# A decoder layer with recurrence, attention and a dense mixture of eight experts: new block sizes, a woven order, and folded attention weights

### What does this kernel compute?

```python
# 1: recurrence; conv1d has 4 taps, the gates are block-diagonal 16x16 blocks
xn = layernorm(x);  xr, y = split(xn @ W_xy.T)
xc = causal_conv1d(xr)
gate_x, gate_a = sigmoid(blockdiag(xc, ig_w) + ig_b), sigmoid(blockdiag(xc, ag_w) + ag_b)
log_a = -8 * gate_a * softplus(a_param);  a = exp(log_a)
h = scan(a, xc * gate_x * sqrt(-expm1(2 * log_a)))          # along the 64 tokens
x = x + (gelu(y) * h) @ W_resid.T
# 2: attention over 64 context rows (no projection) and 64 new rows of each sequence
xn = layernorm(x)
q, k, v = xn @ wq.T, [ctx; xn @ wk.T], [ctx; xn @ wv.T]
x = x + softmax(q @ k.T / 16) @ v @ wo.T
# 3: eight experts, all computed for every token, weighted by a "golden zone" router
xn = layernorm(x);  weights = golden(sigmoid(xn @ Wr / temperature))    # 8 per token
x = x + sum_e weights[e] * ((silu(xn @ Wg[e]) * (xn @ Wu[e])) @ Wd[e])
```

### What was edited?

The whole program is new. The parts that the prediction speaks of:

- Blocks have 2, 4, 4, 4 and 2 tiles of 128 tokens, so the first and the last have 256 tokens. The input of the first block is loaded tile by tile.
- The hardware loop is gone: 40 expert steps (8 experts times 5 blocks) are written out in one static order. Steps of block 0 start as soon as its layers are done and are woven between the layers of the later blocks; experts 0 to 5 are loaded twice, first for the early blocks and again for the later ones.
- Attention is folded. A product of the weights (Wq with Wk, Wo with Wv) is computed once on TensorE; the scores are taken of the normalized input itself against `Wq'·ctx` and `Wq'Wk·x`, and the values are `Wo·ctx` and `WoWv·x`, so queries and output projection are gone and two products of the context are new. All four are plain float32, not split, and the division of the attention's input and output is gone. The attention's product has 64 probability rows by 256 columns for each sequence, and the probabilities' transposes are halved.
- PSUM has fixed shares: four banks for the experts and the context's products, two for attention and the router, two for the recurrence (and for the experts' down product from step 8 on).
- Some work changes engine: squares go from GpSimd to ScalarE.

```diff
+TILES = (2, 4, 4, 4, 2)
+LOADS = ((0, (0,)), (1, (0,)), (2, (0,)), (3, (0, 1)), (4, (0, 1, 2)), (5, (0, 1, 2)),
+         (6, (0, 1, 2, 3, 4)), (7, (0, 1, 2, 3, 4)), (0, (1, 2, 3, 4)), (1, (1, 2, 3, 4)),
+         (2, (1, 2, 3, 4)), (3, (2, 3, 4)), (4, (3, 4)), (5, (3, 4)))
+STEPS = [(load, e, blk) for load, (e, blks) in enumerate(LOADS) for blk in blks]
...
-        pT = banks[0:2]
-        pA = banks[2:4]
-        pB = banks[4:6]
-        pS = banks[6:8]
+        pF = banks[0:4]
+        pS = banks[4:6]
+        pA = banks[6:8]
...
-                    split_product(pB[n][:], lambda k: w_q_hi[:, k, cols], lambda k: w_q_lo[:, k, cols],
-                                  lambda k: x2t_hi[:, k, :], lambda k: x2t_lo[:, k, :], q_done)
...
+            def fold(n):
+                lhs, rhs = ((w_k, w_q), (w_v, w_ot))[n]
+                for c in range(C):
+                    product(pF[n][:, D * c:D * c + D], lambda k: lhs[:, k, chunk(c)], lambda k: rhs[:, k, :],
+                            s_fold if c else None)
+            def k_context(b, n):
...
+                product(pF[2 + n][:, 0:WIDTH[b]], lambda k: w_q[:, k, chunk(n)],
+                        lambda k: ctx_in[:, k, 0:WIDTH[b]], kctx_done.sem)
+            def v_context(b, n):
...
+                for t in range(2 * n, 2 * n + 2):
+                    product(pF[n][:, D * (t % 2):D * (t % 2) + D], lambda k: ctx_in[:, k, chunk(t)],
+                            lambda k: w_ot[:, k, :], vctx_done.sem if t % 2 else None)
+            def k_new(b, n):
...
+                product(pS[n][:, 0:WIDTH[b]], lambda k: qk[:, k, chunk(n)],
+                        lambda k: x2t[:, k, 0:WIDTH[b]], knew_done.sem)
...
+            t1(0)
+            for c in range(2):
+                xr(0, c)
+            for c in range(2):
+                k_context(0, c)
...
+            fold(0)
+            fold(1)
...
+            t3(0)
+            router(0)
+            for c in range(2):
+                half_of_gate_up(0, c)
+            for c in range(2):
+                resid(1, c)
+            t1(2)
+            for c in range(2):
+                half_of_gate_up(1, c)
+            down(0)
+            for c in range(2):
+                xr(2, c)
...
```

More of the change, by code:

```diff
@@ L291, in _, with load_expert @@
[L291 to L300, removed]
+            def load_expert(load):
+                if load > 0:
+                    sp_eng.wait_ge(wlo_done.sem, wlo_done.at(load - 1, 3))
+                sp_eng.dma_start(w_raw[:], w_experts[LOADS[load][0]]).then_inc(s_landed, 16)
@@ L642, in _ @@
[L642 to L652 removed]
+                tiles = TILES[b]
@@ new lines, in _ @@
+            for c in range(2):
+                sigmoid(0, 1, c)
+            for c in range(2):
+                decay_of(0, c)
+            for c in range(2):
+                tanh_of(0, c)
+            for c in range(2):
+                square(0, c)
+            for c in range(2):
+                root(0, c)
+            for c in range(2):
+                gelu(0, c)
+            take_fold(1)
+            take_vctx(0, 0)
+            expert_hi(0)
+            for c in range(2):
+                take_t1(1, c)
@@ new lines, in _ @@
+            take_xr(1, 0)
+            for c in range(2):
+                take_t2(0, c)
+            for c in range(2):
+                take_knew(0, c)
+            take_xr(1, 1)
+            expert_hi(1)
+            take_kctx(1, 0)
+            exponentials(0)
+            for c in range(2):
+                sigmoid(1, 0, c)
+            take_kctx(1, 1)
+            take_vnew(0, 0)
+            take_tp(0)
+            for c in range(2):
+                sigmoid(1, 1, c)
+            for c in range(2):
+                decay_of(1, c)
@@ new lines, in _ @@
+            for c in range(2):
+                tanh_of(1, c)
+            for c in range(2):
+                square(1, c)
+            take_vctx(1, 0)
+            for c in range(2):
+                take_t3(0, c)
+            take_vctx(1, 1)
+            for c in range(2):
+                root(1, c)
+            for c in range(2):
+                gelu(1, c)
+            silu(0, 0)
+            route_tanh(0)
+            route_exponentials(0)
+            for c in range(2):
+                take_t1(2, c)
@@ new lines, in _ @@
+            exponentials(1)
+            take_vnew(1, 0)
+            for c in range(2):
+                tanh_of(2, c)
+            for c in range(2):
+                square(2, c)
+            take_tp(1)
+            take_vnew(1, 1)
+            expert_hi(3)
+            for c in range(2):
+                root(2, c)
+            gelu(2, 0)
+            for c in range(2):
+                take_kctx(2, c)
+            for c in range(2):
+                take_vctx(2, c)
+            gelu(2, 1)
@@ new lines, in _ @@
+            for c in range(2):
+                take_t3(1, c)
+            silu(3, 0)
+            round_h(3, 0)
+            expert_hi(4)
+            route_tanh(1)
+            for c in range(2):
+                take_t1(3, c)
+            silu(4, 0)
+            route_exponentials(1)
+            for c in range(2):
+                take_t2(2, c)
+            silu(4, 1)
+            for c in range(2):
+                take_knew(2, c)
+            round_h(4, 0)
+            take_xr(3, 0)
+            round_h(4, 1)
@@ new lines, in _ @@
+            take_xr(3, 1)
+            for c in range(2):
+                sigmoid(3, 0, c)
+            silu(5, 0)
+            exponentials(2)
+            take_vnew(2, 0)
+            round_h(5, 0)
+            sigmoid(3, 1, 0)
+            take_tp(2)
+            take_vnew(2, 1)
+            sigmoid(3, 1, 1)
+            for c in range(2):
+                decay_of(3, c)
+            for c in range(2):
+                tanh_of(3, c)
+            for c in range(2):
+                square(3, c)
@@ new lines, in _ @@
+            root(3, 0)
+            for c in range(2):
+                take_kctx(3, c)
+            for c in range(2):
+                take_vctx(3, c)
+            root(3, 1)
+            for c in range(2):
+                gelu(3, c)
+            for c in range(2):
+                silu(6, c)
+            for c in range(2):
+                take_t3(2, c)
+            for c in range(2):
+                round_h(6, c)
+            for c in range(2):
+                take_t1(4, c)
+            route_tanh(2)
@@ new lines, in _ @@
+            route_exponentials(2)
+            expert_hi(5)
+            for c in range(2):
+                take_t2(3, c)
+            for c in range(2):
+                take_xr(4, c)
+            for c in range(2):
+                silu(7, c)
+            for c in range(2):
+                take_knew(3, c)
+            for c in range(2):
+                round_h(7, c)
+            sigmoid(4, 0, 0)
+            exponentials(3)
+            take_vnew(3, 0)
+            sigmoid(4, 0, 1)
+            take_tp(3)
@@ new lines, in _ @@
+            take_vnew(3, 1)
+            for c in range(2):
+                sigmoid(4, 1, c)
+            for c in range(2):
+                decay_of(4, c)
+            expert_hi(6)
+            for c in range(2):
+                take_kctx(4, c)
+            take_vctx(4, 0)
+            for c in range(2):
+                tanh_of(4, c)
+            square(4, 0)
+            silu(8, 0)
+            square(4, 1)
+            for c in range(2):
+                root(4, c)
+            gelu(4, 0)
@@ new lines, in _ @@
+            for c in range(2):
+                take_t3(3, c)
+            gelu(4, 1)
+            for c in range(2):
+                silu(9, c)
+            round_h(8, 0)
+            for c in range(2):
+                round_h(9, c)
+            route_tanh(3)
+            for c in range(2):
+                silu(10, c)
+            for c in range(2):
+                round_h(10, c)
+            silu(11, 0)
+            round_h(11, 0)
+            route_exponentials(3)
+            for c in range(2):
+                take_t2(4, c)
@@ new lines, in _ @@
+            for c in range(2):
+                take_knew(4, c)
+            for c in range(2):
+                silu(12, c)
+            silu(13, 0)
+            for c in range(2):
+                round_h(12, c)
+            expert_hi(7)
+            round_h(13, 0)
+            silu(13, 1)
+            exponentials(4)
+            take_vnew(4, 0)
+            take_tp(4)
+            round_h(13, 1)
+            for c in range(2):
+                silu(14, c)
+            for c in range(2):
+                take_t3(4, c)
@@ new lines, in _ @@
+            for c in range(2):
+                round_h(14, c)
+            silu(15, 0)
+            route_tanh(4)
+            route_exponentials(4)
+            round_h(15, 0)
+            silu(16, 0)
+            silu(17, 0)
+            round_h(16, 0)
+            round_h(17, 0)
+            silu(17, 1)
+            expert_hi(8)
+            silu(18, 0)
+            round_h(17, 1)
```

(369 more changed lines are left out.)

1842 lines of the change are left out of this document (1011 added, 831 removed).

### What does the profiler show before the change?

One profiled execution on the slowest core, in us unless ns is written; L12 is line 12 of the kernel. 1 busy time (PEld: TensorE's weight loads), 2 busy tenths in 40 slices (PEclk: granted clock), 3 DMA queues, 4 the chain that ended last, 5 costly groups with the idle time before them and its releaser, 6 DMA issues.

```text
span 478.9 us, 6844 instructions
## 1 busy us (share of the span) xinstructions
PE 430.9 (90%) x2464; PEld 364.6 (76%) x2464; DVE 281.5 (59%) x609; ACT 205.5 (43%) x311; POOL 166.5 (35%) x130
## 2 busy tenths in 40 slices
PE   2677695979997998979989999999999999999996
PEld 1346273858876987868879888888989888888985
DVE  4869867889886687786773334343433334343433
ACT  2364380667667645426543242442333432432321
POOL 3171180144125003234434353272353434542322
PEclk9988787998999999997999999999999999999999
DMA  7602001100110230010001001010010010000022
GB/s 251 189 0 66 1 1 44 38 8 1 45 44 1 44 111 0 2 53 15 1 0 67 1 15 52 1 66 0 0 66 0 0 66 0 0 0 0 1 88 88
DMA packets 16725, 17.07 MB, mean 36 GB/s; under 512 B 9024, under 2 KB 15168, under 8 KB 16704
## 3 DMA queue, kind: packets, MB, share of 16 engines
q1 hardware_dynamic: 16128, 15.99, 10.3%
q10 hardware_dynamic: 576, 0.80, 0.5%
HBM read 14.70 MB, written 2.10 MB: 35 GB/s over the span
## 4 chain that ended last, share of the span: by engine, by line
PE 62%; DVE 22%; issue 6%; ACT 5%; POOL 2%; DMA 1%; POOLq 0%; DVEq 0%; ACTq 0%
PE bank L673 55%; PE bank L663 4%; DVE xn L990 4%; DVE xc L1013 3%; PE bank L684 2%; DVE stats L978 1%; POOL rstd L326 1%; DMA temp<-temperature 1%; PE bank L720 1%; DVE tnh L1022 1%; DVE h L1036 1%; POOL gated L334 1%; PE bank L779 1%; DVE h L1038 1%; DVE h_lo L997 1%
## 5 line engine op out<-in xcount | busy, mean ns | idle before, releaser
L673 PE MATMUL bank<-x3t_hi,w_hi 128*128 128x512 f32 x256 | 101.5, 397 | 4.3 <-DVE gated L1166 3.4
L549 ACT ACTIVATE sig<-bank 128x512 f32<-128x512 f32 x64 | 38.3, 598 | 149.1 <-PE bank L673 149.0
L673 PE MATMUL bank<-x3t_hi,w_lo 128*128 128x512 f32 x256 | 101.0, 395 | 0.0
L673 PE MATMUL bank<-x3t_lo,w_hi 128*128 128x512 f32 x256 | 101.0, 394 | 0.0
L362 POOL TENSOR_TENSOR h_lo<-gated,h_hi 128x512 fp32r<-128x512 f32 x32 | 40.7, 1290 | 99.3 <-ACT h_hi L565 99.3
L673 PE MATMUL bank<-w_hi,h_hi 128*128 128x256 f32 x256 | 71.7, 280 | 1.1 <-POOL h_lo L362 1.1
L673 PE MATMUL bank<-w_hi,h_lo 128*128 128x256 f32 x256 | 71.7, 280 | 0.0
L673 PE MATMUL bank<-w_lo,h_hi 128*128 128x256 f32 x256 | 71.6, 280 | 0.0
L1183 DVE SCALAR_TENSOR_TENSOR x_all<-bank,combine,x_all 128x256 f32<-128x256 f32 x128 | 55.7, 479 | 21.6 <-PE bank L673 21.6
L362 POOL TENSOR_TENSOR h_lo<-a,h_hi 128x512 fp32r<-128x512 f32 x32 | 40.7, 1290 | 64.5 <-ACT h_hi L565 64.5
L673 PEld LDWEIGHTS bank<-x3t_hi,w_hi 128*128 128x128 f32 x256 | 48.6, 190 | 14.8 <-DVE gated L1166 4.4
(11 more groups left out here) (147 smaller groups left out, 760.6 us busy)
## 6 DMA issues: line engine op xcount, KB each, us to landing
w_raw<-w_experts SPq DMA_DIRECT2D x8, 768.0 KB, 4.3
keys_all<-ctx_t SPq DMA_DIRECT2D x8, 256.0 KB, 3.7
v_ctx<-ctx SPq DMA_DIRECT2D x4, 512.0 KB, 3.3
out<-x_all SPq DMA_DIRECT2D x8, 256.0 KB, 2.2
x_all<-x SPq DMA_DIRECT2D x1, 1536.0 KB, 12.7
w_raw<-w_qko SPq DMA_DIRECT2D x1, 768.0 KB, 5.2
x_all<-x SPq DMA_DIRECT2D x1, 512.0 KB, 4.2
w_raw<-w_xy SPq DMA_DIRECT2D x1, 512.0 KB, 6.1
```

The lines of the kernel that those rows point to most:

```text
L549: act.activation(silu_g[:, parity, f, :], gu_banks(n, f)[0][:], ACT.Silu).then_inc(silu_done.sem, 1)
L673: last = pe.matmul(dst, p(k), q(k), start=(n == 0), stop=(n == 3 * C - 1))
```

### How long did it take before?

| | before |
|---|---|
| median of 3 runs | 482.29 us (481.21 to 482.34) |
| the profiled execution's own time | 480.67 us |
| its span | 478.9 us |
| TensorE matmul busy | 430.9 us (90%), 2464 matmuls |
| VectorE, ScalarE, GpSimd busy | 281.5, 205.5, 166.5 us |
| chain of work that ended last | PE 62%, DVE 22%, issue 6%, ACT 5%, POOL 2% |

### What did the forecast say?

TensorE was taken to bound the kernel once it has work. Winning 20 us at the beginning and 12 later, paying 12 of added work and saving 2 at the tail gave -22 us: 460 us, range 440 to 482.

### Did it help?

Run time went down by 4.1%.

The changed kernel takes 461.63 us (461.32 to 462.99, 4 runs) where the kernel before takes 482.31 us beside it (481.21 to 483.09); the ratio is 0.9585, with a 95% interval of 0.9567 to 0.9604. That is 20.7 us less. The profiled execution took 461.94 us with a span of 460.2 us.

What follows compares the result with a forecast made beforehand.

Steps and rivals of the forecast that it cites:

- TensorE bounds the kernel once it has work: Expert stretch: TensorE is never idle, 8.3 us for a step of 48 matmuls, so the 32 steps cost 265 us.
- most of its idle time before was waiting for normalized tiles: TensorE in the kernel before: most idle time waits for VectorE's normalized tiles, 21.2 us in 12 waits.
- Twelve us of the later idle time: After the first 84 us: expert steps of block 0 fill later blocks' gaps, winning 12 of about 18 us idle.
- Twenty us at the beginning: First 84 us: half-sized first block and gap fillers win 20 of 39 us of idle time and clock loss.
- Twelve us more TensorE work: TensorE's own work: attention products add 10 us, the fold 3.5, fewer transposes give back 1.6; net 12 us more.
- The step from split to plain products: Attention products, 256 columns: two plain instructions at 0.216 us replace three split at 0.117, so 0.43 instead of 0.35 us.
- Two us off the end of the span, by a half-sized last block: End of the kernel: a half-sized last block shortens the tail by some 2 us.
- The strongest way to the other side: Woven stretch: expert matmuls stand behind layer waits, VectorE becomes the limit, nothing is won; 494 us. Any slowdown over 0.3%: 0.14.

### Why was the prediction right, and which of its terms were not?

The prediction was 460 us by a sum of -22 us: 20 us less idle time and clock loss before 84 us, 12 us less idle time behind it, 2 us off the tail, against 12 us more TensorE work. The kernel took 461.63 us, 20.7 us less. The direction is right, and so is the cause, TensorE's waits filled with other work. That the sum came so close is luck: the gain at the beginning was half of what was forecast, and too high a price for the work and a clock loss behind 84 us that the sum left out made up for it. The larger part of the gain came behind 84 us and not, as forecast, at the beginning.

**The main cause is the weaving of expert steps between the layers.** With every expert step put behind the layers of the first four blocks, and the layers kept as they are, the kernel took 495.9 us instead of 461.6: 34 us, of which its trace shows 24 as idle TensorE time and 10 as TensorE running at a lower clock after that idle time. The work at full clock was the same within 1 us, 424 us. Without weaving, the rest of the rewrite is no gain in this order: it is 13.7 us slower than the kernel before (482.2 us beside it); in the profiled executions, 15.8 us apart, that is 7 us more idle time, 0 to 2 us more lost to the clock and 7 to 8 us more work. These 34 us hold for the layers in the order written for weaving. Giving the unwoven layers two idle banks did not shorten them (497.5 us); a wholly new order was not tried, and how much of the 34 us comes from a chain that now goes through five blocks instead of four is not shown.

**TensorE bounds the kernel once it has work: right.** From 84 to 250 us it now rests 2.5 us of 166 (12.9 before) at a granted clock of 1.00 (0.94 to 1.00 before). That most of its idle time before was waiting for normalized tiles was too strong: those waits are 21.2 of 48.0 us, less than half.

**Twelve us of the later idle time: nearly right.** Behind 84 us TensorE's idle time went from 17.5 to 7.3 us, 10.2 us less. The kernel before also lost 4.7 us to a lower clock there, which the sum left out, and the kernel after loses none: with the gaps filled, the granted clock stayed at 1.00.

**Twenty us at the beginning: the first mis-sized term.** Idle time and clock loss before 84 us went from 39.2 to 29.1 us, 10 us less. The prediction argued that a first block of half the size halves most operations of its chain, and that products of the context, of the weights and of the experts fill the gaps. The expert steps brought the idle time down, from 30.5 to 24.1 us; without them it was 30.4, so by this measure the other fillers brought none of it. But the chain ahead of block 1's output product is no shorter: from the start of block 0's output product to the start of block 1's pass 38.9 us, as before (34.3 to 73.2 us, before 44.6 to 83.4). One thing that stands in it is ScalarE, which got new work: squares that GpSimd did before, and copies of the two products of the context, while the copy of the queries is gone. It was busy 14.1 us from 50 to 74 us before, and 22.8 after. ScalarE's timeline after, in the stretch ahead of TensorE's 4.6 us wait for the recurrence's output of block 1:

```profile
56.76 1.28 ACT L578 ACT_TABLE_LOAD   x1
58.05 1.34 ACT L578 ACTIVATE a<-sig,neg_decay 128x512 f32<-128x512 f32 x2
59.30 1.32 ACT L583 ACTIVATE tnh<-sig,decay 128x512 f32<-128x512 f32 x2
60.52 1.14 ACT L592 ACTIVATE mult<-a 128x512 f32<-128x512 f32 x2
61.56 1.19 ACT L617 ACTIVATE vs<-bank 64x512 f32<-64x512 f32 x2
62.77 0.66 ACT L548 ACTIVATE x3t<-bank 128x256 f32<-128x256 f32 x2
63.32 1.20 ACT L617 ACTIVATE vs<-bank 64x512 f32<-64x512 f32 x2
64.54 1.28 ACT L597 ACT_TABLE_LOAD   x1
65.83 1.16 ACT L597 ACTIVATE mult<-tnh 128x512 f32<-128x512 f32 x2
```

No bracket with idle time stands behind any line: ScalarE goes from one to the next, and the root at 65.83 us, which the scan needs, stands behind three lots of copies, two for attention and one for the router. Loads of a function table take 1.28 us each; from 50 to 74 us there are seven, where there were three before, the first of each reaching in. The Trainium skill, page "ScalarE activation tables: per-element evaluation and per-set limits", section "What a function is on this engine", puts two functions of different sets one load of 1283 ns apart; the trace agrees, with 1.28 us each. That ScalarE's queue holds the beginning is read from the trace and not shown by a run of its own. What a run did show is that a gain at the head of the chain is passed on, but that a gap filler taken away costs clock: with a product of block 1's context moved behind block 0's output product, that product started 2.9 us earlier, but at a granted clock of 0.50, after a wait of 6.4 us, and ended 1.1 us earlier. Of that, 0.9 us was left at block 0's router, and the kernel was 1.1 us faster (460.5 us), where the ranges of the two kernels meet. What the half first block is worth in the total time is open. It brings its own part of the chain forward: in a kernel without weaving, block 0's recurrence was ready at 31.6 us with the half block and at 42.6 with a whole one. But the kernel with the whole first block, 527.1 us against 495.9, also had two small last blocks, in an order not made for them, and lost much of its time there.

**Twelve us more TensorE work: the second mis-sized term.** It is 6 to 7 us. The step from split to plain products held: 0.216 us for each of two instructions of 256 columns. What the prediction put at nothing is that the attention's last product now goes to 64 columns of the array for each sequence, two of them side by side. It takes 1.88 us for a block of 512 tokens; in the kernel before it took 3.70 us, from its first start to the next product:

```profile
89.35 0.38 PE L808 MATMUL bank<-probs_t,v_ctx 128*128 128x128 f32 x2
...
93.05 1.88 PE L720 MATMUL bank<-xc,w 128*128 128x512 f32 x4
```

That is 7.3 us over four blocks, more than the whole miss of 5 to 6 us; what takes the other 2 us or so back is not shown. With the order of these products alone changed, so that the halves come one after the other, the same 16 took 2.78 us and the kernel 463.9 us.

**Two us off the end of the span, by a half-sized last block: wrong, and small.** From 250 us on TensorE rests 4.6 us before and 4.8 after, and behind its last matmul 3.5 us pass in both kernels.

**The strongest way to the other side did not come.** VectorE did not become the limit of the woven stretch; it is busy 113.95 of the 166 us from 84 to 250 us, where it was 131.53 before.

### What carries over to other kernels?

Where one engine is the limit in one stage and waits in another, first look for independent work of the limited stage that can be moved into the waits of the other. Put its worth at the idle time plus what the lower clock takes after it: here 24 and 10 us. Here a rewrite of the chain brought nothing while the waits stayed. And when work moves to an engine that looked free on average, add up its queue in the stretch where the chain runs through it.

### What did the runs show of the hardware that was not expected?

Matmuls to the two halves of the array's columns overlapped more or less by their order alone: 16 of 256 columns took 1.88 us in turn and 2.78 us half by half, both less than 3.46 us, the sixteenfold of 0.216. Within one half the starts stay 0.216 us apart in either order. In the second order the second half's products start beside the fifth of the first half's eight, though they are written behind all eight; why they start there is open.
